# The Mamba stage of a fused attention, MoE and Mamba kernel: another form of the decay, of the states' part and of D, and a static order of its own for each engine

### Which function is being tuned?

```
def _ssd(xdt, dA, Bmat, Cmat):
    ...
    Lmat = _segsum_exp(A_r)                       # exp(sum of dA from j+1 to i), 0 above the diagonal
    Y_diag = jnp.einsum('bcin,bcjn,bhcij,bcjhp->bcihp', C_c, B_c, Lmat, x_c)
    A_cum = jnp.cumsum(A_r, axis=-1)
    decay_states = jnp.exp(A_cum[..., -1:] - A_cum)
    states = jnp.einsum('bcin,bhci,bcihp->bchpn', B_c, decay_states, x_c)
    chunk_decay = jnp.exp(A_cum[..., -1])
    def step(prev, inp):
        s, dec = inp
        new = prev * dec[..., None, None] + s
        return (new, prev)
    ...
    Y_off = jnp.einsum('bcin,bchpn,bhci->bcihp', C_c, prior, jnp.exp(A_cum))
    return (Y_diag + Y_off).reshape(b, L, h, p)
zxbcdt = u @ in_proj_w.T
z, xBC, dt = ...
dt = jax.nn.softplus(dt + dt_bias)
xBC = silu(causal depthwise convolution of xBC, 4 taps, + conv_b)
x, Bmat, Cmat = ...
y = _ssd(x * dt[..., None], dt * A, Bmat, Cmat)
y = y + D_param[None, None, :, None] * x
y = y * jax.nn.silu(z)
y = y * jax.lax.rsqrt(jnp.mean(y * y, axis=-1, keepdims=True) + EPS) * norm_w
return y @ out_proj_w.T + out_proj_b
```

### What does the change do?

- The decay matrix is no longer made from a masked copy of dA. PE adds, in PSUM, a constant that is very negative above the diagonal (identity times `later`) and the running sums of dA along a row; ACT takes the exponential with the negated running sum of the partition as bias (`decay_matrix`), 8 instructions of 128 elements a partition. The mask product m_gm and the tensor m_L go.
- Three small matmuls (`sums`) give running sums, sums to the chunk's end and whole sums for each token; their exponentials are `m_dec`. The 1,024-wide exponential m_erow goes, and with it the product m_ce of C with it: C times the earlier states is formed unscaled (`y_before`) and ACT scales it per token on the way out of PSUM (`scale_before`, 6 instructions), DVE adds it.
- x times dt is made by ACT from PSUM with a scale per partition (`step_inputs`, 8 instructions) instead of a copy to m_xtok and a product on POOL.
- D times x is formed by PE, as x times a diagonal matrix `dskip`, in the same PSUM group as y.
- front, back and ORDER are gone: each engine has a list of tasks of its own for each step s, with batches s, s - 1 and s - 2. The waits for buffers are written out; m_dt and m_dA have two buffers.

The diff, cut to the functions that hold the changed operations and to the new orders (removed lines stand in the kernel above):

```diff
+        allone = lay([P])
+        dskip = lay([H2, P])
...
+        m_dt = [lay([T, H2]) for p in range(2)]
+        m_dA = [lay([T, H2]) for p in range(2)]
+        m_dec = [lay([3, T, H2]) for p in range(2)]
+        m_ncum = [lay([T, H2]) for p in range(2)]
-        m_xtok = lay([T, H2, P])
-        m_L = lay([T, H2, P])
-        m_erow = lay([T, H2, P])
-        m_ce = lay([T, H2, P])
-        m_gm = lay([T, P])
+        m_yo = lay([T - 1, H2, P])
...
-        ORDER = "bffbffbbffbfbfb"
+        CUMS = slice(320, 320 + 3 * T * H2)
...
+            def to_state(b):
+                pool.wait_ge(K["m_xdt"], b + 1)
+                pool.wait_ge(K["m_dec"], 2 * b + 2)
+                if b:
+                    pool.wait_ge(K["m_P"], b)
+                decay = m_dec[b % 2][:, 1, 0:T - 1].rearrange("p c (h o) -> p c h o", o=1).broadcast_to([P, T - 1, H2, P])
+                nc.gpsimd.tensor_tensor(m_xst, m_xdt[:, 0:T - 1], decay, ALU.mult).then_inc(K["m_xst"], 1)
+                pool.wait_ge(K["m_xst"], b + 1)
...
+            fetch(1, range(T - 1))
+            for s in range(B + 2):
+                if once(s):
+                    norm_rs(s)
+                if once(s - 1):
+                    to_state(s - 1)
+                if once(s - 2):
+                    ffn2_prefix(s - 2)
+                if once(s + 1):
+                    fetch(s + 1, (T - 1,))
+                if once(s - 2):
+                    ffn2_rows(s - 2)
+                    ffn2_scatter(s - 2)
+                if once(s - 1):
+                    gate_rs(s - 1)
+                if once(s):
+                    out_bias(s)
+                if once(s + 2):
+                    fetch(s + 2, range(T - 1))
+                if once(s - 1):
+                    ffn2_rstd(s - 1)
...
+            def step_inputs(b):
+                act.wait_ge(K["m_xtok"], b + 1)
+                act.wait_ge(K["m_dA"], b + 1)
+                if b:
+                    act.wait_ge(K["m_Yd"], b)
+                    act.wait_ge(K["m_xst"], b)
+                for c in range(T):
+                    for h in range(H2):
+                        k = c % 2 * 2 + h
+                        last = nc.scalar.activation(m_xdt[:, c, h], ps[:, 3 + c // 2, k * P:(k + 1) * P], ACT.Copy, scale=m_dt[b % 2][:, c, h:h + 1])
+                last.then_inc(K["m_xdt"], 1)
...
+            def decays(b):
+                act.wait_ge(K["m_cum"], b + 1)
+                    act.wait_ge(K["m_y1"], b - 1)
+                nc.scalar.activation(m_ncum[b % 2].rearrange("p c h -> p (c h)"), ps[:, 2, CUMS][:, 0:T * H2], ACT.Copy, scale=-1.0).then_inc(K["m_dec"], 1)
+                nc.scalar.activation(m_dec[b % 2].rearrange("p k c h -> p (k c h)"), ps[:, 2, CUMS], ACT.Exp).then_inc(K["m_dec"], 1)
+            def decay_matrix(b):
+                act.wait_ge(K["m_row"], b + 1)
+                act.wait_ge(K["m_dec"], 2 * b + 2)
+                if b:
+                    act.wait_ge(K["m_m"], b)
+                for c in range(T):
+                    for h in range(H2):
+                        k = c % 2 * 2 + h
+                        last = nc.scalar.activation(m_el[:, c, h], ps[:, 3 + c // 2, k * P:(k + 1) * P], ACT.Exp, bias=m_ncum[b % 2][:, c, h:h + 1])
+                last.then_inc(K["m_el"], 1)
...
+            def scale_before(b):
+                act.wait_ge(K["m_Y"], b + 1)
+                act.wait_ge(K["m_dec"], 2 * b + 2)
+                if b:
+                    act.wait_ge(K["m_y1"], b)
+                for c in range(1, T):
+                    for h in range(H2):
+                        x = 2 * (c - 1) + h
+                        last = nc.scalar.activation(m_yo[:, c - 1, h], ps[:, 5 + x // 4, x % 4 * P:(x % 4 + 1) * P], ACT.Copy, scale=m_dec[b % 2][:, 0, c, h:h + 1])
+                last.then_inc(K["m_yo"], 1)
+            act.wait_ge(K["m_cw"], 2)
+            for s in range(B + 2):
+                now, old = once(s), once(s - 1)
+                if now:
+                    evac_xn(s)
+                    last_tap(s, 0)
+                    last_tap(s, 1)
+                if once(s - 2):
+                    ffn2_exp(s - 2)
+                    ffn2_row(s - 2)
+                if now:
+                    last_tap(s, 2)
+                    conv_tanh(s, 0)
+                    conv_tanh(s, 1)
+                if old:
+                    scale_before(s - 1)
+                if now:
+                    last_tap(s, 3)
+                    conv_tanh(s, 2)
+                    gate_tanh(s, 0)
+                if old:
+                    squares(s - 1)
+                if now:
+                    gate_tanh(s, 1)
+                    gate_tanh(s, 2)
+                    gate_tanh(s, 3)
+                if old:
+                    evac_y(s - 1)
+                if now:
+                    step_exp(s)
+                    step_inputs(s)
+                    evac_b(s)
+                    decays(s)
+                    conv_tanh(s, 3)
+                if old:
+                    ffn2_norm(s - 1)
+                if now:
+                    decay_matrix(s)
+                if old:
+                    ffn2_evac(s - 1)
...
+                ch(nc.vector.memset(allone, 1.0))
+                for h in range(H2):
+                    ch(nc.vector.tensor_scalar(dskip[:, h], ident[:], dpar[:, h:h + 1], None, ALU.mult))
+                nc.vector.tensor_scalar(later[:], upto[:], NEVER, -NEVER, ALU.mult, ALU.add).then_inc(K["m_const"], 1)
...
+            def weigh(b):
+                dve.wait_ge(K["m_el"], b + 1)
+                dve.wait_ge(K["m_g"], b + 1)
+                if b:
+                    dve.wait_ge(K["m_Yd"], b)
+                nc.vector.tensor_tensor(m_m, m_el, ps[:, 6, :].rearrange("p (c o n) -> p c o n", c=T, o=1).broadcast_to([P, T, H2, P]), ALU.mult).then_inc(K["m_m"], 1)
...
-                        last = nc.vector.scalar_tensor_tensor(m_S[:, c, h], m_S[:, c - 1, h], m_erow[:, c, h, P - 1:P], part[:, h * P:(h + 1) * P], ALU.mult, ALU.add)
+                        last = nc.vector.scalar_tensor_tensor(m_S[:, c, h], m_S[:, c - 1, h], m_dec[b % 2][:, 2, c, h:h + 1], part[:, h * P:(h + 1) * P], ALU.mult, ALU.add)
...
+            def combine(b):
+                dve.wait_ge(K["m_Yd"], b + 1)
+                if b:
+                    dve.wait_ge(K["m_ssq"], T * b)
+                    dve.wait_ge(K["m_yT"], b)
+                ch(nc.vector.scalar_tensor_tensor(m_y[:, 0], m_g[b % 2][:, 0], 0.5, ps[:, 3, 0:2 * P], ALU.mult, ALU.mult))
+                dve.wait_ge(K["m_yo"], b + 1)
+                yd = ps[:, 3:5, :].rearrange("p a (c h n) -> p (a c) h n", h=H2, n=P)
+                nc.vector.tensor_tensor(m_y1[:, 1:], yd[:, 1:], m_yo, ALU.add).then_inc(K["m_y1"], 1)
+            def gated(b):
+                ch.settle()
+                dve.wait_ge(K["m_y1"], b + 1)
+                nc.vector.scalar_tensor_tensor(m_y[:, 1:].rearrange("p c n -> p (c n)"), m_g[b % 2][:, 1:].rearrange("p c n -> p (c n)"), 0.5,
+                                               m_y1[:, 1:].rearrange("p c h n -> p (c h n)"), ALU.mult, ALU.mult).then_inc(K["m_y"], 1)
...
+            norm_stats(0)
+            for s in range(B + 2):
+                now, old = once(s), once(s - 1)
+                if now:
+                    norm(s)
+                if old:
+                    weigh(s - 1)
+                if once(s - 2):
+                    ffn2_shift(s - 2)
+                    ffn2_pick(s - 2)
+                if old:
+                    states(s - 1)
+                if now:
+                    conv(s, 0)
+                if once(s - 2):
+                    ffn2_gate(s - 2)
+                if now:
+                    conv(s, 1)
+                    silu(s, 0)
+                    conv(s, 2)
+                if old:
+                    combine(s - 1)
+                    gated(s - 1)
+                if now:
+                    conv(s, 3)
+                    gate(s, 0)
+                    silu(s, 1)
+                    gate(s, 1)
+                    gate(s, 2)
+                    gate(s, 3)
+                    step_abs(s)
+                    silu(s, 2)
+                    step_size(s)
+                if old:
+                    residual_m(s - 1)
+                    ffn2_stats(s - 1)
+                if now:
+                    silu(s, 3)
+                if once(s + 1):
+                    norm_stats(s + 1)
...
+            def sums(b):
+                pe.wait_ge(K["m_dA"], b + 1)
+                pe.wait_ge(K["m_zg"], 4 * b + 4)
+                n = T * H2
+                for k, w in enumerate((upto[:], after, allone)):
+                    last = nc.tensor.matmul(ps[:, 2, CUMS][:, k * n:(k + 1) * n], w, m_dA[b % 2].rearrange("p c h -> p (c h)"), start=True, stop=True)
+                last.then_inc(K["m_cum"], 1)
+            def rows_of_sums(b):
+                pe.wait_ge(K["m_dA"], b + 1)
+                pe.wait_ge(K["m_xdt"], b + 1)
```

(183 more changed lines are left out.)

311 lines of the change are left out of this document (80 added, 231 removed).

### Where does the old version spend its time?

One profiled execution on the slowest core, in us unless ns is written; L12 is line 12 of the kernel. 1 busy time (PEld: TensorE's weight loads), 2 busy tenths in 40 slices (PEclk: granted clock), 3 DMA queues, 4 the chain that ended last, 5 costly groups with the idle time before them and its releaser, 6 DMA issues. The chain is left out here.

```text
span 1176.2 us, 14596 instructions
## 1 busy us (share of the span) xinstructions
PE 780.9 (66%) x4693; PEld 430.8 (37%) x4693; DVE 777.2 (66%) x1636; ACT 514.6 (44%) x1003; POOL 604.1 (51%) x884
## 2 busy tenths in 40 slices
PE   4756655439998988988989563665665665665170
PEld 2455543102232222322223241354554554555050
DVE  4899981338998988888995222787566656764051
ACT  2401111008887878878888321333343333333130
POOL 5587773203255473745525314444747647436445
PEclk9977776559999999999999776788778768758585
DMA  7090001372232212222000042000101101000040
GB/s 167 1 217 0 0 0 16 55 116 28 38 43 42 28 35 28 37 40 40 3 3 2 1 108 52 12 7 11 19 20 24 19 7 24 10 1 19 26 128 10
DMA packets 62109, 42.23 MB, mean 36 GB/s; under 512 B 10356, under 2 KB 60364, under 8 KB 62038
## 3 DMA queue, kind: packets, MB, share of 16 engines
q1 hardware_dynamic: 44758, 29.96, 13.2%
q10 hardware_dynamic: 9088, 7.13, 2.8%
q0 software_dynamic: 8192, 4.29, 2.2%
HBM read 15.51 MB, written 18.97 MB: 29 GB/s over the span
## 5 line engine op out<-in xcount | busy, mean ns | idle before, releaser
L1339 DVE TENSOR_REDUCE arena<-ps 128x1 f32<-128x512 f32 x512 | 321.7, 684 | 82.2 <-PE ps L1817 79.0
L1080 ACT ACTIVATE arena<-ps 128x512 f32<-128x512 f32 x512 | 276.4, 596 | 78.1 <-PE ps L1828 74.8
L1817 PE MATMUL ps<-arena 48*128 48x512 bf16 x512 | 171.1, 403 | 27.3 <-DMA arena<-arena 22.6
L1828 PE MATMUL ps<-arena 51*128 51x512 bf16 x512 | 156.1, 388 | 23.8 <-DMA arena<-arena 21.2
L1839 PE MATMUL ps<-arena 128*32 128x512 f32 x1024 | 137.9, 611 | 4.1 <-ACT arena L1056 3.2
L1562 DVE SCALAR_TENSOR_TENSOR arena<-ps,arena 128x511 f32<-128x511 f32 (+2 forms) x96 | 71.1, 747 | 33.5 <-ACT arena L1167 31.3
L1828 PEld LDWEIGHTS ps<-arena 51*128 51x128 bf16 x512 | 31.8, 94 | 163.3 <-ACT arena L1080 119.2
L850 POOL DMA_INDIRECT x<-slot_y,arena x32 | 50.9, 1589 | 45.0 <-DMA slot_y<-arena 32.2
L1742 PE MATMUL ps<-arena,ident 128*128 128x128 f32 x512 | 60.6, 283 | 10.3 <-ACT arena L958 10.3
L1742 PEld LDWEIGHTS ps<-arena,ident 128*128 128x128 f32 x512 | 60.8, 200 | 13.6 <-DVE arena L444 10.8
L439 POOL TENSOR_TENSOR arena<-arena 128x1024 f32 (+1 forms) x20 | 55.4, 2769 | 12.8 <-DVE arena L1263 6.5
(11 more groups left out here) (267 smaller groups left out, 1806.2 us busy)
## 6 DMA issues: line engine op xcount, KB each, us to landing
arena<-arena SPq DMA_DIRECT2D x180, 64.0 KB
slot_b<-zeros ACTq DMA_DIRECT2D x1, 4128.0 KB, 27.6
arena<-slot_b SPq DMA_DIRECT2D x8, 516.0 KB, 7.3
slot_a<-zeros ACTq DMA_DIRECT2D x1, 2064.0 KB, 14.2
arena<-slot_a SPq DMA_DIRECT2D x8, 258.0 KB, 5.1
arena<-in_attn_a_x SPq DMA_DIRECT2D x8, 256.0 KB, 4.9
slot_y<-arena SPq DMA_DIRECT2D x8, 256.0 KB, 2.3
out<-x SPq DMA_DIRECT2D x8, 256.0 KB, 3.2
```

The costliest lines, as they stand in the source:

```text
L1080: nc.scalar.activation(eb[q % 8][:], ps[:, ST + q % 3, :], ACT.Exp, scale=SCALE).then_inc(K["exp"], 1)
L1339: nc.vector.tensor_reduce(mx[u % 2][:, k, h:h + 1], ps[:, SS + s % 3, :], AX.X, ALU.max).then_inc(K["max"], 1)
L1817: nc.tensor.matmul(ps[:, SS + s % 3, :], qpk[c % R][lo:lo + PROD, hp, k * P:(k + 1) * P], kpk[c % R][lo:lo + PROD, hp, :], start=True, sto ...
L1828: nc.tensor.matmul(ps[:, ST + q % 3, :], kpk[c % R][lo:lo + KA, hp, k * P:(k + 1) * P], qpk[c % R][lo:lo + KA, hp, :], start=True, stop=Tr ...
```

### How fast was the old version?

| | |
|---|---|
| time, median of 3 | 1179.71 us (1177.03 to 1180.77) |
| the profiled execution's own time | 1178.03 us |
| its span | 1176.2 us |
| busy over the span: PE / DVE / ACT / POOL | 780.9 / 777.2 / 514.6 / 604.1 us |
| granted TensorE clock, mean of the span | 0.815 |

### What did the forecast say?

No engine was taken as full; DVE's waits in a loop around all engines bound the stage. About 26 us of DVE work plus 10 us idle gave 36 us a batch, 6.7 less, times eight about 54 us: 1126 us (1088 to 1165).

### Faster or slower?

Run time went down by 6.0%.

| | before | changed |
|---|---|---|
| median | 1180.24 us (4 runs, 1177.03 to 1182.08) | 1109.39 us (4 runs, 1107.02 to 1112.43) |
| span of the profiled execution | 1176.2 us | 1105.3 us |
| ratio | | 0.9404, 95% interval 0.9372 to 0.9436 |
| busy PE / DVE / ACT / POOL | 780.9 / 777.2 / 514.6 / 604.1 us | 776.9 / 766.2 / 539.8 / 550.8 us |

What follows compares the result with a forecast made beforehand.

Steps and rivals of the forecast that it cites:

- No engine is full; the gain is DVE's waits: Mamba stage: no engine is full; some 14 us of a 42.7 us batch are DVE waits in a loop around all engines.
- DVE's work falls by 2.5 us a batch: DVE in the Mamba stage: without the mask product and half the weighting, busy time falls about 2.5 us, to about 26.
- The weighting is halved, since it reads one operand from PSUM: DVE's weighting in each batch: 2.57 us, estimated at 1.3 us with one operand read from PSUM.
- POOL loses 6 us a batch: POOL in the Mamba stage: m_ce (2.35 us) and two products like it go, so busy time falls by 6 us.
- ACT's short instructions cost 6 to 7.5 us a batch more: ACT: three instructions of about 1.0 us become 22 at 0.4 to 0.48 us, costing 9 to 10.5 us a batch.
- 10 us of idle time stay on DVE, most of them at the tail, behind ACT: Step's tail: ACT needs about 10 us while DVE has 7 us of work; with a few 1 us waits, 10 us idle.
- an unbroken loop of ACT, DVE and PE at 43.5 us a batch: Rival: short ACT instructions and new buffer waits close a loop; kernel about 1186 us; chance of slower 0.09.
- PE trades differences and scaled states for D, about even: PE in the Mamba stage: the differences and scaled states go and D comes, leaving its work about even.

### Why was the prediction right, and which of its terms were off?

The forecast was 1126 us (1088 to 1165), a gain of 54 us, from 42.7 to 36 us a batch. Measured were 1109.4 us, a gain of 70.9 us, and 33.8 us a batch. The direction and the kind of gain (DVE's waits) were right; that the total came as near as it did is in part luck, as two terms were off in opposite ways: DVE's work came out 2.3 us a batch above the forecast, its idle time 4.5 us below.

**The main cause.** The change takes three products in SBUF off POOL and gives each engine an order in which the batch before has a whole step to go around; the gain needs both. With the new operations in the old common order the kernel took 1150.6 us (28.8 us faster than before), with the old operations in separate orders 1167.0 us (12.4 us faster), with both 1109.4 us (70.9 us faster). With both, and two products of 1,024 elements on POOL that nothing uses, it took 1163.2 us when they stood at the step's tail and 1145.1 us when they stood at the next step's head. So two products on POOL are enough to keep the separate orders from paying: of the 41 us that the orders gave on top of the new operations, 5.5 are left in the better place and none in the worse. They do it in two ways. In the queue, they hold back the power of the norm, which DVE waits for: with the two unused products at the tail this wait was 7.6 us a batch instead of 1.5, and DVE's idle time 12.7 us a batch instead of 5.5. And beside DVE, they hold up some of its instructions on SBUF: with them at the next step's head the norm's four took 5.67 us instead of 2.36, and DVE was busy 31.1 us a batch instead of 28.3; in a kernel with the old operations in separate orders one instruction of 0.68 us took 4.60 us next to two products. The kernel before had both: DVE waited 4.0 us for a power behind a product on POOL and 5.7 us for a chain through two more, and its weighting took 2.57 us.

**"No engine is full; the gain is DVE's waits."** Right. DVE was busy 28.3 us of a batch before and after, and its idle time fell from 14.4 to 5.5 us, which is the whole gain of 8.9 us.

**"DVE's work falls by 2.5 us a batch."** Too much, and more than the two terms named for it, 0.68 us for the mask product and 1.27 for half of the weighting, which make 1.95. Over the whole kernel DVE's busy time fell by 11.0 us, 1.4 a batch. What was saved in the weighting was partly given back in the norm, whose four instructions, beside POOL's product with the decays, take 2.4 us instead of 1.1.

**"The weighting is halved, since it reads one operand from PSUM."** The size was right (2.57 to 1.21 us), the reason incomplete. With both operands in SBUF again in the changed kernel it also took 1.21 us: before, POOL's product x times dt had started 0.3 us ahead of it and run beside it.

**"POOL loses 6 us a batch."** Right: 604.1 - 550.8 = 53.3 us, 6.7 a batch. But the forecast gave it no weight, since POOL was not full. This is the step that was missing: the products were counted as work of an engine with idle time, not as time in which the norm's power can't start and some of DVE's instructions are held up.

**"ACT's short instructions cost 6 to 7.5 us a batch more."** Too much: 25.2 us in all, 3.2 a batch. The price per instruction was near (0.38 us, forecast 0.40 to 0.48), but eight in a row overlap and take 2.2 us, starting 0.26 us apart, not 3.1.

**"10 us of idle time stay on DVE, most of them at the tail, behind ACT."** Measured 5.5 us. The forecast's own parts, a tail of 10 us on ACT beside 7 us of work on DVE and a few waits of 1 us, come to less than 10. The tail from dA to the last of the eight exponentials is 8.3 us, and DVE is idle in it for 2.5 us. Nor was ACT the limit. With ACT's 22 instructions made 3, without the scales per token, the kernel took 1115.1 us, no less than the changed kernel. In the stage it was slower: at a granted clock of 0.82 instead of 0.87, the first two projections on PE took 1.92 and 1.81 us instead of 1.49 and 1.11, and DVE's first convolution came 1.7 us later. The way to the other side that the forecast named, an unbroken loop of ACT, DVE and PE at 43.5 us a batch, did not close.

**"PE trades differences and scaled states for D, about even."** Right by busy time, 780.9 us before and 776.9 after over the kernel. As the clock rose between the two, this does not say that the work is the same.

**The clock** was no term of the forecast. It rose from 0.77 to 0.87 in the stage as PE's share of busy time went from 109.2 to 140.1 of 180 us, and a higher mean says that PE stands at the upper of its two levels (2.4 GHz) for more of the time. In one batch of the changed kernel the eight transposes of y took 1.09 us and the output projection 2.26 us; before, 1.92 and 3.26 us. That is 1.8 us in this batch, on the chain from y to the residual. The Trainium skill says the like in "TensorE: Matmul & The Clock Gate", section "HAM oscillation — how this bites in real kernels": a loop in which PE idles in every pass, there for a DMA, starts its matmuls cold each time. The rows agree in direction: before, PE had been idle for 4.1 us ahead of the last gate projection that precedes those transposes, in the changed kernel for 1.6 us ahead of them. How much of the 70.9 us the clock makes was not measured by itself, nor whether it is more than an effect of the shorter waits.

**Why POOL blocks DVE.** The runs show that some DVE instructions on SBUF, when a product on POOL has started first, end just after it. With the two unused products at the step's head the norm ended at 883.74 us and POOL's last product at 883.41; with the old operations in separate orders and the gathers first, the instruction of 4.60 us ended at 880.62 and POOL's second product at 880.06. In that same kernel the weighting, with both operands in SBUF, started 0.10 us ahead of a product on POOL: it took its usual 1.22 us, and POOL's product 2.46 instead of 1.48. Other DVE instructions were not held up: with the two unused products at the tail, the statistics of a norm, with one input in SBUF, took 0.87 us beside them as without them, and in the kernel before the convolution, which reads PSUM, took its 0.75 us beside POOL's bias addition of 1.81 us. The Trainium skill states this in "SBUF — State Buffer", section "🔬 SBUF: two separate sides": the pair of SBUF ports that VectorE and GpSimd share is "an exclusive lock, not a bandwidth split", held for the whole instruction, against a DVE instruction with two SBUF inputs or in a mode that uses both port pairs. By that rule the trace's 4.60 us for an instruction of 0.68 us, which has two SBUF inputs, is a wait for the lock, and the trace agrees. The norm's instructions have one tensor input in SBUF, and no row shows their mode.

**What stays open.** About 30 us come only when both halves are there. Two products on POOL take away 36 to 54 us, so they can account for these 30; but no run shows how the rest of the old operations (the longer chain through mask product, differences and exponential) shares in it. With POOL's gathers put ahead of the products, the old operations in separate orders still took 1156.3 us.

### What carries over to other kernels?

Where no engine is full, price a change by the idle time it takes off the engine that waits, and test the order and the operations apart: here they gave 12 and 29 us alone and 71 together. Look at what stands on POOL at the moment when DVE works on two inputs in SBUF, even if POOL is half idle; its products can be time of DVE too, and a power or gather behind them is late by their length. And taking work off an engine that has slack need not gain anything, as with ACT here, where the stage took 12 us more at a lower clock of PE.

### What did the hardware show that was not expected?

- A DVE instruction of 0.68 us took 4.60 us beside two POOL products, and four of the norm took 5.67 us instead of 1.11 us without a POOL product beside them. The same weighting, from two operands in SBUF, took 2.57 us where a POOL product had started ahead of it and 1.21 us without one; where the weighting started first, it took 1.22 us and POOL's product was late.
- ACT instructions of 128 elements with a scale or bias per partition read 0.38 us each but follow one another every 0.26 us (8 in 2.17 us).
- PE's granted clock changed with the order of the other engines' work: 0.77 in the stage before, 0.87 in the changed kernel, 0.77 again with two unused products on POOL at the tail.
